# Reordering the ends of layers 0 and 1 and the hand-over from the mamba block to layer 1

**Trace summary.** How to read it: one execution, slowest core, us unless ns; L and a number is a source line. 1 busy time by engine, 2 the same in 40 slices (tenths; PEclk the granted TensorE clock), 3 DMA queues, 4 the chain that set the end, 5 groups by cost and what they waited for, 6 DMA issues and landing times. The chain is left out here.

```text
span 3134.0 us, 48863 instructions
## 1 busy us (share of the span) xinstructions
PE 2979.7 (95%) x17936; PEld 2234.1 (71%) x17936; DVE 2239.1 (71%) x3549; ACT 1505.4 (48%) x3252; POOL 1716.2 (55%) x1597
## 2 busy tenths in 40 slices
PE   8799999994999999999999999999999689999998
PEld 7645555553777887788778877887787567777775
DVE  3288989985877777777777777777777666666543
ACT  2357767765343333333333343334333377666663
POOL 0148899984766676676667666766676311111110
PEclk9999999997999999999999999999999799999999
DMA  5322333332322332223222322232222543444423
GB/s 192 113 70 93 104 107 105 107 110 93 117 88 72 92 117 77 82 91 114 77 86 91 106 86 85 92 106 77 91 94 92 170 133 126 143 148 151 162 69 100
DMA packets 198941, 331.48 MB, mean 106 GB/s; under 512 B 50592, under 2 KB 87072, under 8 KB 198192
## 3 DMA queue, kind: packets, MB, share of 16 engines
q1 hardware_dynamic: 198272, 327.58, 32.6%
q10 hardware_dynamic: 432, 0.79, 0.1%
HBM read 249.98 MB, written 78.32 MB: 105 GB/s over the span
## 5 line engine op out<-in xcount | busy, mean ns | idle before, releaser
L94 PE MATMUL mb_ps<-mb_yh,mb_wih 128*128 128x512 f32 (+1 forms) x1216 | 494.8, 407 | 16.8 <-DVE mb_cv L1159 7.5
L95 PE MATMUL mb_ps<-mb_yl,mb_wih 128*128 128x512 f32 (+1 forms) x1216 | 483.0, 397 | 0.0
L96 PE MATMUL mb_ps<-mb_yh,mb_wil 128*128 128x512 f32 (+1 forms) x1216 | 482.0, 396 | 0.0
L1317 POOL TENSOR_TENSOR mb_xw<-mb_xp,shared 128x192 f32<-128x192 f32 x256 | 214.6, 855 | 352.4 <-DVE shared L1197 251.7
L1159 DVE SCALAR_TENSOR_TENSOR mb_cv<-mb_ps,shared,mb_cv 128x511 f32<-128x511 f32 (+2 forms) x480 | 355.8, 741 | 57.0 <-ACT mb_cv L1029 44.9
L1724 POOL TENSOR_TENSOR l_sc<-l_sc,l_rs 128x616 f32<-128x616 f32 x64 | 77.9, 1217 | 515.6 <-DVE l_rs L1702 515.6
L1324 POOL TENSOR_TENSOR shared<-shared,mb_g 128x512 f32<-128x512 f32 x256 | 324.7, 1289 | 0.0
L1197 DVE TENSOR_TENSOR_SCAN shared<-shared,first_eyes 128x512 f32<-128x512 f32 x256 | 317.0, 1274 | 0.2 <-DMA shared<-scratch_decay 0.2
L1330 POOL TENSOR_TENSOR shared<-mb_ct,shared 128x384 f32<-128x384 f32 x256 | 296.3, 1177 | 0.0
L94 PEld LDWEIGHTS mb_ps<-mb_yh,mb_wih 128*128 128x128 f32 (+1 forms) x1216 | 224.0, 184 | 85.9 <-DVE mb_cv L1159 14.5
L1309 POOL TENSOR_TENSOR shared<-shared 128x512 f32<-128x512 f32 x128 | 164.9, 1288 | 214.5 <-DVE shared L1168 214.5
(11 more groups left out here) (238 smaller groups left out, 7388.8 us busy)
## 6 DMA issues: line engine op xcount, KB each, us to landing
shared<-scratch_decay SPq DMA_DIRECT2D x128, 512.0 KB, 5.3
shared<-scratch_prefix SPq DMA_DIRECT2D x128, 384.0 KB, 4.1
first_x<-in_xT SPq DMA_DIRECT2D x64, 256.0 KB, 2.7
l_xb<-in_x SPq DMA_DIRECT2D x64, 256.0 KB, 3.2
scratch_y<-l_y SPq DMA_DIRECT2D x64, 256.0 KB, 3.5
first_y<-scratch_y SPq DMA_DIRECT2D x64, 256.0 KB, 4.6
scratch_o<-first_y SPq DMA_DIRECT2D x64, 256.0 KB, 4.7
early_o_in<-scratch_o SPq DMA_DIRECT2D x64, 256.0 KB, 5.8
```

What stands on the lines that cost most here:

```text
L94: e.matmul(out, w[0], x[0], start=start, stop=False)
L95: e.matmul(out, w[0], x[1], start=False, stop=False)
L96: return e.matmul(out, w[1], x[0], start=False, stop=stop)
L1317: e.tensor_tensor(xw[:, :, cols], xp[:, i % 2, 0:TQ - 1, cols], gm[:, i % GR, j, P - 1:LATE:P].unsqueeze(2).broadcast_to([P, TQ - 1, 64]), ...
```

**Timings so far.**

- time, median of 3 runs: 3135.29 us
- time of the profiled execution: 3135.84 us
- its span: 3134.0 us
- TensorE matmul busy: 2979.7 us (95%)
- VectorE busy: 2239.1 us (71%)
- ScalarE busy: 1505.4 us (48%)
- GpSimd busy: 1716.2 us (55%)
- TensorE waits before mamba's first transpose, longest one: 25.8 us
- TensorE waits before layer 1's first transpose, longest one: 16.1 us
- TensorE waits before layer 0's first product, longest one: 9.5 us

**Task.**

```python
# layer 0
q = x @ Wq + bq;  k = ctx @ Wk + bk;  v = ctx @ Wv + bv       # 16 heads of 32
scores = clip(0.5 * (s * mask) + 0.5 * s, -50, 50)            # s = q k' / sqrt(32)
resid = x + softmax(scores) @ v @ Wo + bo
x = (resid - mean) * rsqrt(var + 1e-5) * gamma + beta
# layer 1, mamba2
zxbcdt = rms(x, norm_w) @ in_proj_w                           # rms divides by the root of the mean square
y = scan(conv, dt, A, B, C) + D_skip * xh
u = rms(y * silu(z), gnorm_w)
h = x + u @ out_proj_w
# layer 1, cross attention
xn = layernorm(h) * ln_w + ln_b
x = h + softmax(mask(xn @ Wq (enc @ Wk)')) @ (enc @ Wv) @ Wo
```

**Modification.** At the start of layer 0, ScalarE splits the first x and wq before it issues three small loads and loads its function table; the low part of wo goes from VectorE to GpSimd, and q's copy goes ahead of wo's high part. Near the end of layer 0 the loads for mamba are issued three slots later, behind the last loads of x; gamma and beta of all of the last 8 tiles (not of every second) are applied by VectorE instead of GpSimd; and the last four tiles are normalised in one slot. In mamba, the inverse root of mean squares that layer 1 needs first is worked out at its end, and a fourth row of o and y is loaded (a ring of 4 instead of 3 in layer 1). In layer 1, the output products of the last 7 tiles go to two PSUM banks in turn. In the diff a line of "..." marks what is left out.

```diff
-            return i > DRAIN and (i - DRAIN) % 2 == 1
+            return i >= DRAIN
...
-                return late_shifted, (i - DRAIN) // 2
-            return shifted, sum(not by_vector(j) for j in range(i))
+                return late_shifted, i - DRAIN
+            return shifted, i
...
-            e.dma_start(bo[:], spread(a["bo0"])).then_inc(bo_loaded.sem, 16)
-            e.dma_start(gamma[:], spread(a["gamma0"])).then_inc(gamma_loaded.sem, 16)
-            e.dma_start(beta[:], spread(a["beta0"])).then_inc(beta_loaded.sem, 16)
-            e.preload_act_table_set("natural_log_exp_and_others")
...
+            e.dma_start(bo[:], spread(a["bo0"])).then_inc(bo_loaded.sem, 16)
+            e.dma_start(gamma[:], spread(a["gamma0"])).then_inc(gamma_loaded.sem, 16)
+            e.dma_start(beta[:], spread(a["beta0"])).then_inc(beta_loaded.sem, 16)
+            e.preload_act_table_set("natural_log_exp_and_others")
...
-                if t < KT:
-                    w.wait_ge(wo_loaded[t])
-                    e.activation(wo[0][:, t, :], raw["wo"][:, t, :], ACT.Copy, scale=1.0).then_inc(wo_high.sem, 1)
...
-                if 0 <= t - NORM < SLOTS:
+                if t < KT:
+                    w.wait_ge(wo_loaded[t])
+                    e.activation(wo[0][:, t, :], raw["wo"][:, t, :], ACT.Copy, scale=1.0).then_inc(wo_high.sem, 1)
+                if 0 <= t - NORM < SLOTS - TQ:
...
+                if t - NORM == SLOTS - TQ:
+                    for q in range(TQ - 1):
+                        normalise(SLOTS - TQ + q)
...
+                if t - NORM == SLOTS - TQ:
+                    normalise(SLOTS - 1)
...
-            def split_weight(name, k, whole, high, low, scale):
-                w.wait_ge(high, k)
-                e.scalar_tensor_tensor(out=whole[1][:, k, :], in0=raw[name][:, k, :], scalar=scale, in1=whole[0][:, k, :].bitcast(F32),
-                                       op0=ALU.mult, op1=ALU.subtract).then_inc(low.sem, 1)
+            def split_weight(k):
+                w.wait_ge(wq_high, k)
+                e.scalar_tensor_tensor(out=wq[1][:, k, :], in0=raw["wq"][:, k, :], scalar=HD0 ** -0.5, in1=wq[0][:, k, :].bitcast(F32),
+                                       op0=ALU.mult, op1=ALU.subtract).then_inc(wq_low.sem, 1)
...
-                split_weight("wq", k, wq, wq_high, wq_low, HD0 ** -0.5)
+                split_weight(k)
...
-                if t < KT:
-                    split_weight("wo", t, wo, wo_high, wo_low, 1.0)
...
-                    w.wait_ge(late_scaled, (i - DRAIN) // 2)
+                    w.wait_ge(late_scaled, i - DRAIN)
...
-                    w.wait_ge(scaled, shifted_at(i)[1])
+                    w.wait_ge(scaled, i)
...
+                if t < KT:
+                    w.wait_ge(wo_high, t)
+                    e.tensor_tensor(wo[1][:, t, :], raw["wo"][:, t, :], wo[0][:, t, :].bitcast(F32), ALU.subtract).then_inc(wo_low.sem, 1)
...
-                if t == SLOTS:
+                if 0 <= t - PROJECT + 3 < SLOTS:
+                    i = t - PROJECT + 3
+                    b, q = divmod(i, TQ)
+                    w.wait_ge(summed, i - XR)
+                    e.dma_start(xb[:, i % XR, :], a["x"][b, q * P:(q + 1) * P, :]).then_inc(x_loaded[i % XR].sem, 16)
+                if t == SLOTS + PROJECT - 4:
...
-                if 0 <= t - PROJECT + 3 < SLOTS:
-                    i = t - PROJECT + 3
-                    b, q = divmod(i, TQ)
-                    w.wait_ge(summed, i - XR)
-                    e.dma_start(xb[:, i % XR, :], a["x"][b, q * P:(q + 1) * P, :]).then_inc(x_loaded[i % XR].sem, 16)
...
-        next_small, next_rows, next_scaled = s.dma("next_small", 2), s.dma("next_rows", 11), s.one("next_scaled")
+        next_small, next_rows, next_scaled = s.dma("next_small", 2), s.dma("next_rows", 12), s.one("next_scaled")
+        next_ss, next_vu, next_log, next_guess, next_step = s.dma("next_ss"), s.one("next_vu"), s.one("next_log"), s.one("next_guess"), s.one("next_step", 3)
...
+                w.wait_ge(next_vu)
+                e.preload_act_table_set("natural_log_exp_and_others")
+                e.activation(next_["ru"][:], next_["vu"][:], ACT.Ln).then_inc(next_log.sem, 1)
+                w.wait_ge(next_log)
+                e.activation(next_["ru"][:], next_["ru"][:], ACT.Exp, scale=-0.5).then_inc(next_guess.sem, 1)
...
+                w.wait_ge(next_ss)
+                e.tensor_scalar(next_["vu"][:], next_["ss"][:], 1.0 / DI, EPS, ALU.mult, ALU.add).then_inc(next_vu.sem, 1)
...
+                w.wait_ge(next_guess)
+                e.tensor_tensor(next_["t1"][:], next_["ru"][:], next_["ru"][:], ALU.mult).then_inc(next_step.sem, 1)
+                w.wait_ge(next_step, 0, 0)
+                e.tensor_tensor(next_["t1"][:], next_["t1"][:], next_["vu"][:], ALU.mult).then_inc(next_step.sem, 1)
+                w.wait_ge(next_step, 0, 1)
+                e.tensor_scalar(next_["t1"][:], next_["t1"][:], -0.5, 1.5, ALU.mult, ALU.add).then_inc(next_step.sem, 1)
+                w.wait_ge(next_step, 0, 2)
+                e.tensor_tensor(next_["ru"][:], next_["ru"][:], next_["t1"][:], ALU.mult)
...
-                        e.dma_start(next_["ss"][:], scratch["ssq"][0]).then_inc(next_rows.sem, 16)
+                        e.dma_start(next_["ss"][:], scratch["ssq"][0]).then_inc(next_ss.sem, 16)
...
-                for loaded in (next_small, next_rows, *next_wq, *next_wo):
+                for loaded in (next_small, next_rows, next_ss, *next_wq, *next_wo):
...
-    for n, shape in (("lw", [P, KT]), ("lb", [P, KT]), ("qb", [P, KT]), ("eye", [P, P]), ("ss", [P, TQ]), ("o_in", [P, 3, D]), ("y_in", [P, 3, D]),
-                     ("kt", [P, KT, C]), ("v", [C, 2, D])):
+    for n, shape in (("lw", [P, KT]), ("lb", [P, KT]), ("qb", [P, KT]), ("eye", [P, P]), ("ss", [P, TQ]), ("o_in", [P, 4, D]), ("y_in", [P, 4, D]),
+                     ("vu", [P, TQ]), ("ru", [P, TQ]), ("t1", [P, TQ]), ("kt", [P, KT, C]), ("v", [C, 2, D])):
...
-    IR, HR, NR, SR, LR = 3, 6, 2, 3, 3
+    IR, HR, NR, SR, LR = 4, 6, 2, 3, 3
...
-        vu, ru, t1 = sb("vu", [P, TQ]), sb("ru", [P, TQ]), sb("t1", [P, TQ])
+        vu, ru, t1 = (early[n] for n in ("vu", "ru", "t1"))
...
+        def out_bank(i):
+            return QU if i > SLOTS - 8 and i % 2 else OU
...
-                w.wait_ge(out_ready, i - 1)
+                w.wait_ge(out_ready, i - 1 if out_bank(i - 1) == out_bank(i) else i - 2)
+                if out_bank(i) == QU:
+                    w.wait_ge(q_ready, SLOTS - 1)
...
-                    done = mm3(e, ps[:, OU, :], [c_[:, b % 2, k, q * P:(q + 1) * P] for c_ in cs], [w_[:, k, :] for w_ in wo], k == 0, k == KT - 1)
+                    done = mm3(e, ps[:, out_bank(i), :], [c_[:, b % 2, k, q * P:(q + 1) * P] for c_ in cs], [w_[:, k, :] for w_ in wo], k == 0, k == KT - 1)
...
-                root(b, vu, ru, vu_ready, ru_log, ru_guess)
+                root(b - 1, vu, ru, vu_ready, ru_log, ru_guess)
...
-            root_u(0)
...
-                w.wait_ge(ru_step, b - 1)
+                w.wait_ge(ru_step, b - 2)
...
-            mean_square(0)
-            refine(0, vu, ru, t1, ru_guess, ru_step)
...
-                    refine(t // TQ, vu, ru, t1, ru_guess, ru_step)
+                    refine(t // TQ - 1, vu, ru, t1, ru_guess, ru_step)
...
-                    e.tensor_tensor(ot[:, i % LR, :], ps[:, OU, :], rest[:, i % LR, :], ALU.add).then_inc(out_ready.sem, 1)
+                    e.tensor_tensor(ot[:, i % LR, :], ps[:, out_bank(i), :], rest[:, i % LR, :], ALU.add).then_inc(out_ready.sem, 1)
...
-                    w.wait_ge(ru_step, b)
+                    w.wait_ge(ru_step, b - 1)
...
-                w.wait_ge(vu_ready, b - 1)
+                w.wait_ge(vu_ready, b - 2)
...
```

**Outcome.** New time over old: 0.9949, so faster.

The changed kernel takes 3120.56 us (median of 5 runs, 3118.05 to 3121.57) against 3135.29 us before (median of 5, 3134.2 to 3139.73): 14.7 us less, a ratio of 0.9949 with a 95% interval of 0.9935 to 0.9963. The two profiled executions lie a little further apart, 16.7 us, with spans of 3117.3 and 3134.0 us.

The account below looks back on a forecast made before the run. TensorE was taken to bound the kernel inside the stages, with gains only from serial chains where they begin and end. Four ends summed to 18.3 us, less one for collisions: 3118.0 us, range 3110.5 to 3125.0.

Parts of the forecast that it names:

- 6.3 us at the start of layer 0: Start of layer 0: 2.8 us from the cleared front of the first split plus 3.5 us from VectorE's wait and work.
- 3.5 at its end: End of layer 0: x tile's 2.19 us wait gone, gamma and beta on VectorE, against later input weights; 3.5 us counted.
- 3 at the start of layer 1: Start of layer 1: root's 1.56 us wait and four steps go, 0.8 us given back, fourth row's 1.47 us goes; 3 us.
- 5.5 at its end: End of layer 1: about six products lose 0.78 us of idle and the slow restart, 1 us each; 5.5 us.
- 1 for collisions: Whole kernel: one us taken off the 18.3 us sum for new collisions.
- the two moves of wo: Front of layer 0's first division: VectorE's 4.16 us wait and 1.35 us work leave; 3.5 of 5.5 us counted.
- The term beside it: Front of layer 0's first split: table load of 1.28 us and three issues of about 1.5 us leave; 2.8 us.
- the right collision: End of layer 0: late input weights land about 734 us, tile 55's store queues behind them, tile 59 waits for it.

**Why the prediction was right, and which of its terms were mis-sized.**

The forecast was 3118.0 us (3110.5 to 3125.0), as a sum of four ends: 6.3 us at the start of layer 0, 3.5 at its end, 3 at the start of layer 1 and 5.5 at its end, less 1 for collisions. Measured were 3120.56 us, 14.7 us less than before. The traces give 6.9, 2.2, 2.9 and 5.3 us for the four, less 0.5 us in layer 1's middle, which is 16.8 us for the two profiled executions. The direction and the places were right, since TensorE is the bound inside the stages and did the same work (2978.3 against 2979.7 us busy). The first end was right in its sum by luck: of its two terms one was worth nothing and the other twice its price.

The main cause of the gain is the start of layer 0, and there the two moves of wo: its low part from VectorE to GpSimd and its high part behind q's copy. "Mask product 5" is here VectorE's product of tile 5's scores with the mask. With the loads and the table load back in front and both moves undone it started at 182.70 us, with the loads and the table load alone put back at 174.95 us: 7.75 us. The two moves were only undone together, so their shares are not known. Before, VectorE's work on one tile's scores, ScalarE's exponential, wo's high part, wo's low part and the next mask product formed a ring, with VectorE sitting idle 4.16 us in it. I had priced this at 3.5 us, as one delay in front of the first division that later tiles have slack to absorb. But the ring comes round in each of the first slots: with the moves undone the distances between the first four mask products were 3.4, 3.1 and 2.2 us longer, and only the next gave back 2.4 us. By mask product 63, 5.9 us of the 7.75 us are left in these two kernels. Of the rest, 1.6 us went between mask products 5 and 8, where both ran the same 133 matmuls: in 29.05 us at a mean granted clock of 0.88 in the earlier kernel, in 27.44 us at 0.94 in the later one (1.00 is 2.4 GHz).

The term beside it was wrong the other way. The table load of 1.28 us and the three issues left the front of the first split, and TensorE ended its first query product 2.8 us earlier than with them put back, as I had counted. But ScalarE splits x tile 4 before it hands over q, and waited 5.79 us for that tile's load, so that q was handed over only 1.1 us earlier. TensorE stood idle for it 3.95 us instead of 2.33 (with them put back), and then ran the first scores in 2.00 us instead of 1.10, at a mean granted clock of 0.57 from 136 to 143 us instead of 1.00. With the loads and the table load put back in front, mask product 5 started at the same time (174.95 against 175.15 us). With q handed over ahead of that split it started at 171.12 us, the scores took 1.10 us, and the kernel took 3115.83 us: the step that failed was to follow an earlier start to the end of the stage without asking what ScalarE's next instruction waits for.

At the end of layer 0 the forecast named the right collision and priced it too low. I expected the store of y tile 55 to stand behind the 4,640 KB load and tile 59 to wait for it, and counted 3.5 us for an end that without it could have won up to 10; the wait was 6.19 us. With the load issued three slots earlier the end of layer 0 was 4.7 us shorter and the kernel took 3115.88 us. The Trainium skill says (DMA: Bandwidth & Descriptors, Queues, rings and completion order) that on each DMA engine descriptors are consumed in the order of the ring. By that rule the store waits its turn behind the load, and the trace agrees: a store issued 0.48 us behind the load is what releases ScalarE 16.3 us later (709.91 to 726.20 us). The term was 3.5 us and measured 2.2. Without the collision this end would be 6.9 us shorter than before the change (53.92 against 60.81 us). VectorE's work on gamma and beta is 2.7 us of that, since with every second tile given back to GpSimd the end was that much longer. The rest, about 4 us if the parts add up, is left to the load of x ahead of the big load and to the four tiles normalised in one slot, which the prediction did not price; neither was undone alone.

At the start of layer 1 the first row of h follows ScalarE's last split of u in mamba by 14.9 us instead of 16.6, which is 1.7 us for the root worked out earlier, and the fourth row's load wait of 1.47 us is gone, 1.6 us in the timeline. Mamba itself took 0.4 us more, which leaves 2.9 us. Only the traces show these two; neither was undone alone.

At the end of layer 1 the second bank takes the 0.78 us of idle and the restart out of each product: 2.80 us from tile to tile instead of 3.86. I counted about six products; it was the last five. With one bank these five took 19.30 us against 14.00, and 19.28 before the change, so the 5.3 us are this edit's alone. Before tile 59 the gap was there too, but slots of 4.0 us did not shrink, with two banks or one.

**What to carry to other kernels.**

Where several engines each run many stages in program order, look for a ring through their orders before pricing a small instruction: here one of 1.35 us, with the wait for its input, cost 2.2 to 3.4 us in each of three slots. After an engine's work is made to start earlier, read what its next instruction waits for: here a load took back most of it, and TensorE, left idle for longer, ran the next matmuls at its low clock and lost the rest. A bulk load for the next stage belongs in the queue where no store or load that a ring of buffers waits for stands behind it: three slots earlier no instruction at the end of layer 0 waited for anything behind it, at the chosen place it cost 4.7 us.

**What the runs showed of the hardware.**

VectorE's addition of two 128x512 tiles in SBUF takes 0.69 us alone, and 1.63 or 1.64 us while GpSimd runs its own. The Trainium skill names this contention (GPSIMD Engine Reference, Specifications): GpSimd's interfaces to SBUF are shared with VectorE, whose instructions with two SBUF inputs contend for them. The trace agrees, with 1.64 us at 733.70 us, in the kernel where both engines applied gamma and beta, against 0.69 us in the changed one.

At the start of layer 0 the low clock went with a longer idle time of TensorE: its first eight score matmuls took 1.10 us in the four kernels where it had waited 0.93 to 2.33 us for q, and 2.00 or 2.01 us in the four where it had waited 3.44 to 4.39 us.

The same instructions do not take the same time from kernel to kernel there either. Four kernels with identical starts had the mask product of tile 5 within 1.1 us of each other, and that of tile 8 within 3.7 us. The mean granted clock differs there (0.91 in the changed kernel from 105 to 200 us, 0.86 in the one with one bank; 1.00 is 2.4 GHz, 0.50 is 1.2 GHz). The windows of the two, with busy time of TensorE first and the granted clock behind GpSimd's:

```profile
105.00:200.00 95.00, 75.89 (x392) 46.56 (x394) 56.04 (x48) 46.65 (x64) 36.48 (x27) 0.91 0.33 100
```

```profile
105.00:200.00 95.00, 76.86 (x368) 46.30 (x367) 52.21 (x44) 45.73 (x63) 34.86 (x26) 0.86 0.32 99
```

TensorE is busier in the second and gets through 24 fewer matmuls. A change of under 4 us at such a start can't be read from one profiled span.

ScalarE's table load of 1.28 us ran again at the start of layer 1 (2468.83 us), 4.2 us after mamba's end had loaded the same set (2464.65 us); nothing waited for it here.
